# Expert scores with the centroids as stationary weights in four column tiles

**Trace summary.** One profiled execution on the slowest core, in us unless ns is written; L12 is line 12 of the kernel. 1 busy time (PEld: TensorE's weight loads), 2 busy tenths in 40 slices (PEclk: granted clock), 3 DMA queues, 4 the chain that ended last, 5 costly groups with the idle time before them and its releaser, 6 DMA issues. The chain is left out here.

```text
span 1534.9 us, 35130 instructions
## 1 busy us (share of the span) xinstructions
PE 1182.6 (77%) x11324; PEld 787.4 (51%) x11324; DVE 917.8 (60%) x2791; ACT 697.7 (45%) x1453; POOL 731.8 (48%) x712
## 2 busy tenths in 40 slices
PE   0799999999999986548899970949996747888890
PEld 0244444444444446416667660839996615666770
DVE  3466766766766665487777106755556487777302
ACT  0466666666676662612232321845553442223240
POOL 0477777777777770014455740025550004544750
PEclk9999999999999995558899995969997557889995
DMA  6000000000000002101111214000002201211217
GB/s 166 3 2 0 0 0 0 0 0 0 0 0 0 0 2 90 51 11 45 46 49 53 80 33 110 0 1 0 0 0 63 79 1 28 70 47 46 65 51 227
DMA packets 67968, 54.49 MB, mean 35 GB/s; under 512 B 12864, under 2 KB 57280, under 8 KB 67904
## 3 DMA queue, kind: packets, MB, share of 16 engines
q1 hardware_dynamic: 51392, 32.70, 7.6%
q0 software_dynamic: 8192, 16.79, 3.8%
q10 hardware_dynamic: 8320, 4.19, 0.9%
HBM read 32.69 MB, written 20.97 MB: 35 GB/s over the span
## 5 line engine op out<-in xcount | busy, mean ns | idle before, releaser
L349 POOL TENSOR_TENSOR patt_aa<-patt_aa,causal_aa 128x512 f32<-128x512 f32 x256 | 319.4, 1276 | 100.5 <-DVE patt_aa L473 100.5
L473 DVE TENSOR_TENSOR patt_aa<-p_second_aa,first_aa 128x512 f32<-128x512 f32 x384 | 247.3, 686 | 163.2 <-ACT first_aa L406 161.4
L1298 POOL DMA_INDIRECT rows_e<-norm_rows,index_e x128 | 123.4, 964 | 367.5 <-DVE index_e L1009 332.7
L406 ACT ACTIVATE first_aa<-p_first_aa 128x512 f32<-128x512 f32 x384 | 208.5, 596 | 146.2 <-PE p_first_aa L564 142.4
L564 PE MATMUL p_first_aa<-q_t_aa,k_t_aa 32*128 32x512 f32 x768 | 217.3, 642 | 30.5 <-ACT first_aa L406 30.5
L564 PE MATMUL p_second_aa<-q_t_aa,k_t_aa 32*128 32x512 f32 x768 | 233.6, 641 | 0.0
L1305 POOL DMA_INDIRECT ffn_rows<-yb_e,index_e x128 | 129.6, 1013 | 62.8 <-issue 39.6
L1210 PE MATMUL p_cnt_e<-reach_e,ones_e 128*128 128x240 bf16 x448 | 86.9, 330 | 81.2 <-DVE reach_e L1055 81.2
L1131 PE MATMUL p_h_e<-rows_t_e,w_e 128*128 128x512 f32 x256 | 143.7, 682 | 0.2
L583 PEld LDWEIGHTS p_z_aa<-patt_aa,v_aa 128*32 128x32 f32 x3072 | 74.7, 109 | 124.0 <-issue 69.0
L1141 PE MATMUL p_y_e<-w_e,hid_e 128*128 128x128 f32 x1024 | 135.3, 275 | 0.0
(11 more groups left out here) (238 smaller groups left out, 2243.1 us busy)
## 6 DMA issues: line engine op xcount, KB each, us to landing
norm_rows<-norm_n SPq DMA_DIRECT2D x32, 256.0 KB, 2.3
w_e<-L_ffn_w SPq DMA_DIRECT2D x32, 256.0 KB
buf_r<-ffn_rows SPq DMA_DIRECT2D x16, 512.0 KB, 6.2
out<-x ACTq DMA_DIRECT2D x8, 512.0 KB, 8.3
rows_e<-norm_rows,index_e POOLq DMA_INDIRECT x128, 2.5
ffn_rows<-yb_e,index_e POOLq DMA_INDIRECT x128
b_e<-L_ffn_b SPq DMA_DIRECT2D x16, 64.0 KB
lanes<-c_lanes SPq DMA_DIRECT2D x1, 256.0 KB, 3.1
```

The costliest lines, as they stand in the source:

```text
L349: pool.tensor_tensor(patt[n % LAG][:, b, :, :], patt[n % LAG][:, b, :, :], causal[:, None, :].broadcast_to([P, 4, P]), ALU.mult).then_inc( ...
L406: act.activation(first[n % 2][:, b, :], p_first[b][:], ACT.Identity).then_inc(first_copied, 1)
L473: dve.tensor_tensor(patt[n % LAG][:, b, :, :].rearrange("p h q -> p (h q)"), p_second[(2 * n + b) % ROOMS][:], first[n % 2][:, b, :], ALU. ...
L1298: pool.indirect_dma_start(rows[lpar][:, j, :], None, norm_rows, bass.IndirectOffsetOnAxis(ap=list_of(l, lpar)[:, j:j + 1], axis=0)).then_i ...
```

**Starting point.**

- time, median of 3 runs: 1539.65 us (1537.92 to 1541.99)
- profiled execution, its time: 1536.71 us
- profiled execution, its span: 1534.9 us
- TensorE matmul busy: 1182.6 us (77%)
- TensorE weight load busy: 787.4 us (51%)
- VectorE busy: 917.8 us (60%)
- ScalarE busy: 697.7 us (45%)
- GpSimd busy: 731.8 us (48%)
- mean granted TensorE clock: 0.863

**Reference program.**

```python
norm = layer_norm(feat, ln_g, ln_b)              # feat: 8192 x 128, float32
scores = jax.lax.stop_gradient(norm @ centroids.T)   # centroids: 8 x 128
sort_by_expert = balanced_assignment(scores)     # each expert takes its top 1024 of the tokens left
routed = feat[sort_by_expert].reshape(E, C, D)
```

**Patch.** The centroids, padded with zeros to 32 columns, become the stationary operand, and each transposed tile of 128 tokens is streamed. The four tiles of a group go to four column tiles of the array, so that their scores land in one 128 x 128 block of PSUM (32 partitions per tile, of which 8 hold scores). ScalarE copies that block to SBUF, TensorE transposes it back two groups later, and VectorE places its 128 x 32 scores four groups later in the score array, from one of four PSUM banks. The loops over groups are written out. The single copy of all scores at the end is gone.

```diff
-            "cent": keep("cent", [P, E]),
+            "cent": keep("cent", [P, 32]),
...
+            dve.memset(k["cent"][:], 0.0).then_inc(cent_cleared, 1)
...
-        p_sc = ps("p_sc")
+        p_sct = [ps(f"p_sct{i}") for i in range(NB)]
+        p_sc = [ps(f"p_sc{i}") for i in range(2)]
...
-            with eng.Fori(0, steps // NB - 1) as i:
-                for b in range(NB):
-                    turn(NB * i + b, b, i)
-            for b in range(NB):
-                turn(steps - NB + b, b, steps // NB - 1)
+            for g in range(steps):
+                turn(g, g % NB, g // NB)
...
             def _(dve):
...
+                    if g >= NB:
+                        place(g - NB, b)
+
+                def place(g, par):
+                    dve.wait_ge(scores_turned, g + 3)
+                    dve.tensor_scalar(scores[:, :, at(GROUP * g, GROUP)], p_sct[par][:, 0:P].rearrange("p (j e) -> p e j", j=GROUP)[:, 0:E, :],
+                                      0.0, None, ALU.add).then_inc(placed, 1)
...
-                dve.tensor_scalar(scores[:, :, :], p_sc[:, :].rearrange("p (n e) -> p e n", e=E), 0.0, None, ALU.add).then_inc(kept, 1)
+                for b in range(NB):
+                    place(steps - NB + b, b)
...
             def _(pe):
...
+                def turn_scores(g, par):
+                    pe.wait_ge(scores_copied, g + 3)
+                    if g >= NB:
+                        pe.wait_ge(placed, 2 + g - NB + 1)
+                    pe.transpose(p_sct[g % NB][:, 0:P], sc_t[par][:], k["ident"][:]).then_inc(scores_turned, 1)
...
                     pe.wait_ge(copied, g + 3)
+                    pe.wait_ge(scores_copied, g + 1)
                     for j in range(GROUP):
-                        mm = pe.matmul(p_sc[:, at((GROUP * g + j) * E, E)], norm_t[b % 2][:, j, :], k["cent"][:],
-                                       start=True, stop=True)
+                        mm = pe.matmul(p_sc[b % 2][32 * j:32 * j + 32, 0:P], k["cent"][:], norm_t[b % 2][:, j, :], start=True, stop=True)
                     mm.then_inc(scored, 1)
+                    if g >= 2:
+                        turn_scores(g - 2, b % 2)
...
             def _(act):
...
+                    if g:
+                        copy_scores(g - 1)
+
+                def copy_scores(g):
+                    act.wait_ge(scored, g + 3)
+                    act.wait_ge(scores_turned, g + 1)
+                    act.activation(sc_t[g % 2][:], p_sc[g % 2][:, 0:P], ACT.Identity).then_inc(scores_copied, 1)
```

More of the change, by code:

```diff
@@ L123, in build @@
         }
+        k["scores"] = keep("scores", [P, E, TILES])
         norm_rows = nc.dram_tensor("norm_rows", (TOKENS, D), F32, kind="Internal").ap()
@@ L146, in load_x @@
     measured = sem("x_measured")
+    cent_cleared = sem("cent_cleared")
     x_dram = d["L0_attn_a_x"].rearrange("b (t p) d -> p (b t) d", p=P)
@@ L156, in _ @@
             sp.dma_start(k["bias"][:], d["L0_ffn_ln_b"].rearrange("(d a) -> d a", a=1)).then_inc(k["norm_consts"], 16)
-            sp.dma_start(k["cent"][:], d["centroids_t"]).then_inc(k["norm_consts"], 16)
+            sp.wait_ge(cent_cleared, 1)
+            sp.dma_start(k["cent"][:, 0:E], d["centroids_t"]).then_inc(k["norm_consts"], 16)
             for name in ("digits", "weight", "before", "lanes", "place", "eighth"):
@@ L657, in normalise_for_experts @@
         norm_t = [sb(f"norm_t{i}", [P, GROUP, P]) for i in range(2)]
-        scores = sb("scores", [P, E, TILES])
+        scores = k["scores"]
+        sc_t = [sb(f"sc_t{i}", [P, P]) for i in range(2)]
+        p_sct = [ps(f"p_sct{i}") for i in range(NB)]
         flip = sb("flip", [P, E, TILES], I32)
@@ L667, in normalise_for_experts @@
         scored = sem(f"scored_{tag}")
+        scores_copied = sem(f"scores_copied_{tag}")
+        scores_turned = sem(f"scores_turned_{tag}")
+        placed = sem(f"scores_placed_{tag}")
         kept = sem(f"scores_kept_{tag}")
@@ L684, in _ @@
             def _(sp):
-                for counter in (copied, scored):
+                for counter in (copied, scored, scores_copied, scores_turned, placed):
                     sp.sem_inc(counter, 2)
@@ L708, in turn @@
                                           k["shift_2"][:, at(n)], ALU.mult, ALU.add).then_inc(norm_done, 1)
+                    if g >= NB:
[4 more added lines that the diff above has]
+                                      0.0, None, ALU.add).then_inc(placed, 1)
                 plan(dve, turn)
-                dve.wait_ge(scored, steps + 2)
-                dve.tensor_scalar(scores[:, :, :], p_sc[:, :].rearrange("p (n e) -> p e n", e=E), 0.0, None, ALU.add).then_inc(kept, 1)
+                for b in range(NB):
+                    place(steps - NB + b, b)
+                dve.wait_ge(placed, steps + 2)
+                dve.tensor_scalar(flip[:], scores[:].bitcast(I32), 31, -2**31, ALU.arith_shift_right, ALU.bitwise_or).then_inc(kept, 1)
                 dve.wait_ge(kept, 1)
-                dve.tensor_scalar(flip[:], scores[:].bitcast(I32), 31, -2**31, ALU.arith_shift_right, ALU.bitwise_or).then_inc(kept, 1)
+                dve.tensor_tensor(key[:], scores[:].bitcast(I32), flip[:], ALU.bitwise_xor).then_inc(kept, 1)
                 dve.wait_ge(kept, 2)
-                dve.tensor_tensor(key[:], scores[:].bitcast(I32), flip[:], ALU.bitwise_xor).then_inc(kept, 1)
-                dve.wait_ge(kept, 3)
                 dve.tensor_scalar(flip[:], key[:], 16, 0xffff, ALU.arith_shift_right, ALU.bitwise_and).then_inc(kept, 1)
                 dve.tensor_scalar(scores[:].bitcast(I32), key[:], 0xffff, None, ALU.bitwise_and).then_inc(kept, 1)
-                dve.wait_ge(kept, 5)
+                dve.wait_ge(kept, 4)
                 dve.tensor_copy(k["high_key"][:], flip[:]).then_inc(kept, 1)
@@ L743, in turn, with finish @@
                     pe.wait_ge(copied, g + 3)
+                    pe.wait_ge(scores_copied, g + 1)
                     for j in range(GROUP):
-                        mm = pe.matmul(p_sc[:, at((GROUP * g + j) * E, E)], norm_t[b % 2][:, j, :], k["cent"][:],
-                                       start=True, stop=True)
+                        mm = pe.matmul(p_sc[b % 2][32 * j:32 * j + 32, 0:P], k["cent"][:], norm_t[b % 2][:, j, :], start=True, stop=True)
                     mm.then_inc(scored, 1)
+                    if g >= 2:
+                        turn_scores(g - 2, b % 2)
+                def finish():
+                    turn_scores(steps - 2, 0)
+                    turn_scores(steps - 1, 1)
                 plan(pe, turn)
+                finish()
             @block.scalar
@@ L759, in turn @@
                                    ACT.Identity, bias=k["bias"][:, 0:1], scale=k["gain"][:, 0:1]).then_inc(copied, 1)
+                    if g:
[4 more added lines that the diff above has]
+                    act.activation(sc_t[g % 2][:], p_sc[g % 2][:, 0:P], ACT.Identity).then_inc(scores_copied, 1)
                 plan(act, turn)
+                copy_scores(steps - 1)
 def experts(nc, sem, d, k, norm_rows, ffn_rows, layer):
```

**Outcome.** Run time went down by 2.4%.

The changed kernel takes 1501.43 us (median of 8 runs, 1499.39 to 1506.98), against 1539.37 us for the kernel before in the same series: about 38 us less by the medians; the ratio is 0.9759, 95% interval 0.9743 to 0.9775. The profiled execution took 1503.38 us, its span is 1501.5 us, and the mean granted TensorE clock is 0.885 (0.863 before).

The account below looks back on a forecast made before the run. TensorE was taken to bound the normalising stage at 2.46 us a group; 0.89 + 0.45 + 0.22 us plus 0.15 us handing over gave 1.7 us, saving 24 us less about 1 us of ends: 1515 us, 1504 to 1527.

Parts of the forecast that it names:

- The direction, and what bounded the stage: Normalising stage: TensorE sets the pace at 2.46 us a group, mostly score weight loads; kernel faster, chance 0.9.
- Four column tiles side by side: Score matmuls: centroids as weights, 128 columns streamed through four overlapping column tiles, 0.45 us a group instead of 1.57 us.
- The rival: Score matmuls: column tiles don't overlap, 1.75 us of scores, 2.9 us a group, kernel 1554 us; slower given 0.05.
- a round of scores: Score matmuls of one group: 0.35 us by a row of that shape, taken as 0.45 us.
- The clock: TensorE in the normalising stage: granted clock taken as 0.50, giving 1.7 us a group and 24 us saved.
- a second case: Normalising stage: the clock may rise with more streamed columns; VectorE then sets about 1.45 us, saving 32 us.
- The sum at 0.50: One group of the normalising stage: TensorE 0.89 + 0.45 + 0.22 = 1.56 us, with handing over 1.7 us.
- turning the scores back: TensorE, each group: one further transpose, a quarter of 0.89 us, put at 0.22 us.
- handing over: Between VectorE and TensorE, each group: VectorE's copy waits for a transpose two groups back, some 0.15 us added.
- VectorE's pace at the raised clock: Normalising stage if the clock rises: VectorE, with 1.11 us of normalising and a 0.2 us copy, sets about 1.45 us.
- The ends: Ends of the two normalising stages: longer by copy, turn and place, giving back about 1 us.

**Why the prediction was wrong about the size.**

**The direction, and what bounded the stage: right.** The forecast had TensorE as the bound of the normalise stage at 2.46 us a group, with most of the score part spent on 128x128 weight loads. With the score part cut, the two stages together went from 84.1 to 48.9 us, 35.2 us less.

**Four column tiles side by side: right as a mechanism.** The rival, four tiles one after the other in 1.75 us and 1554 us, didn't come about. The forecast took a round of scores at 0.35 us from a row of the kernel before and 0.45 us "for the clock of 0.50". That row was itself taken at a granted clock of 0.98 (578 to 580 us). The scores of a group took 0.59 us at 0.50 (591.87 to 592.46 us) and 0.36 us at 1.00 (602.28 to 602.64 us).

**The clock: the step that failed.** The forecast took over the clock of 0.50 from the kernel before, summed a group at 1.7 us and a saving of 24 us by it, and kept a raised clock as a second case at 32 us. The granted clock left 0.50 within about 5 us of TensorE's first transpose in both stages, stayed at 1.00 to the end, and a group took 1.29 us. **That raised clock is the main cause of the measured outcome.** The kernel before with nothing but its centroids padded with zeros to 128 columns and its loops written out, hence with all its 128x128 weight loads, got the same clock and took 1509.94 us, beside 1538.23 us for the kernel before in its series: 28 of the 38 us. In the stages alone, where the other parts of the kernel add no scatter, that is 31.7 of the 35.2 us. The same padding to 32 columns left the clock at 0.50 and the time at 1538.08 us. The other way round, the changed kernel with transposes cut to 32 of a tile's 128 tokens does less work than the changed kernel, stayed at 0.50, and took 1509.56 us, 8 us more.

**The sum at 0.50: mis-sized too, and the errors partly cancelled.** For a group at 0.50 the forecast had 0.89 us of transposes, 0.45 us of scores, 0.22 us of turning the scores back, and 0.15 us of handing over, 1.7 us. Rows at 0.50 give 1.04 us for the transposes and 0.59 us for the scores (first groups of the changed kernel) and 0.40 us for the turning back (the run with short transposes): 2.03 us, by estimate. Had the clock stayed at 0.50, the kernel would have taken about 1525 us by that estimate, 14 us less than before. A clock that was too low and a sum that was too short partly cancelled; that 1515 us missed by only 14 us is luck to that extent.

**The two causes overlap.** The higher clock alone is worth 28 us; the new order alone some 14 us, by the estimate above. Together they give 38 us, less than the sum: at twice the clock the work that the new order takes away is worth about half as much (scores of 1.57 us against 0.59 us at 0.50, of 0.89 us against 0.36 us at 1.00), and a chain of waits through VectorE (below) then sets the pace, not TensorE by itself.

| group time and kernel time | clock 0.50 | clock 1.00 |
|---|---|---|
| old order, 128x128 weights | 2.46 us, 1539.37 us | 1.33 us, 1509.94 us (128 columns) |
| new order, column tiles, short transposes | 1.55 us, 1509.56 us | not run |
| new order, column tiles, full transposes | 2.03 us, about 1525 us (estimate, not run) | 1.29 us, 1501.43 us |

**VectorE's pace at the raised clock: mis-sized.** The forecast had 1.45 us a group with VectorE as the bound, which would have given about 1508 us. It measured 1.29 us, another 5 us over 32 groups, which takes the time below the 1504 us at which the stated range began. What sets the 1.29 us is a closed chain over two groups (starts in us): normalise (600.54), transpose (601.70), score (602.28), turn back (602.64), place (603.00), normalise again (603.11), which is 2.57 us. With the placing moved one group later the group came to VectorE's own 1.12 us, and the two stages lost another 3.8 us. The forecast had added four normalisations, a copy and a handing over as if they ran one after the other; the copy of 0.19 us delays the next normalisation by only 0.11 us.

**The ends: a little short.** About 1 us was put down for both. The groups give 37.4 us (1.17 us x 32) and the stages 35.2 us, so the longer ends give back 2.2 us for both stages, some of it the first groups at the low clock. The last 3 us to the difference of the medians were not located; runs of either kernel spread further than that.

**What to carry to other kernels.**

When TensorE shows as busy without a gap, read the granted clock of that stretch before summing its work: a stage at 0.50 may hold a larger gain than a new order of the operands brings, here 28 us against an estimated 14 us. Ask of a change what it makes TensorE do behind each weight load, and give both clocks a sum from rows taken at that clock; where a kernel already sits at 0.50 with short streams, padding them is a test of a few lines. And take the limit behind TensorE from the chain of waits, since two causes that both run into it don't add up: here 28 us and an estimated 14 us came to 38 us together.

**What the runs showed of the hardware that was not expected.**

TensorE whose records are busy for 8.00 of 8.00 us can stay at 0.50 for a whole stage, as in the kernel before (32.00 of 32.00 us from 592 to 624 us) and with 32 streamed columns. In the same kernel with the same weight loads the clock stayed at 0.50 with 8 and 32 streamed columns, rose after some 14 us of work in one stage and 12 us in the other with 64, and after some 5 us in both with 128. With four column tiles it rose within 5 us, but stayed at 0.50 when the transposes between them were cut to 32 rows and 32 columns. What the clock responds to was not separated further. The share of the profile's busy time alone does not tell it: 8.00 of 8.00 us (600 to 608 us) stood beside 0.50 with 32 columns and beside 1.00 with 128, and 7.12 of 8.00 us beside 1.00 in the changed kernel.

Streamed columns behind float32 weight loads of 128x128 were free at 0.50 up to 64 columns: a group of eight score matmul instructions and four transposes took 2.46 us with 8 and with 32 columns and 2.45 us with 64. With 128 columns it took 1.33 us at 1.00, where twice the clock alone would give 1.23 us.
